# One load of 16 table values in place of 14 on TensorE's sequencer, in the expansion of a graph network kernel

**Trace summary.** The page is one execution under the profiler, slowest core; times in us unless marked ns, Lnnn a source line. Parts: engine busy times, 40 slices in busy tenths (PEclk is TensorE's granted clock), DMA queues, the critical chain, the costliest instruction groups (busy, mean ns, idle before and its releaser), DMA issues.

```text
span 3558.2 us, 55082 instructions
## 1 busy us (share of the span) xinstructions
PE 2329.2 (65%) x11346; PEld 2071.7 (58%) x11347; DVE 2175.6 (61%) x7064; ACT 1134.1 (32%) x3773; POOL 2349.8 (66%) x2372
## 2 busy tenths in 40 slices
PE   3031778776787776777784666887666666666664
PEld 1021677776777775666674656776555555555553
DVE  7896755554555553998785222111677777777776
ACT  0292111111111111111113664111555555545553
POOL 0000777776777776777773777775677777777775
PEclk7555555555555555555555555555778777887777
DMA  7004811111111122676446999886111001111110
GB/s 154 0 1 147 87 52 53 50 52 42 53 50 53 52 58 59 180 213 171 136 148 186 261 264 241 204 200 173 25 25 24 24 24 24 25 24 24 24 23 16
DMA packets 457316, 322.22 MB, mean 91 GB/s; under 512 B 320146, under 2 KB 354447, under 8 KB 457139
## 3 DMA queue, kind: packets, MB, share of 16 engines
q1 hardware_dynamic: 243122, 176.17, 18.4%
q0 software_dynamic: 75328, 76.20, 10.0%
q10 hardware_dynamic: 138688, 68.17, 6.7%
HBM read 191.73 MB, written 136.45 MB: 92 GB/s over the span
## 4 chain that ended last, share of the span: by engine, by line
POOL 35%; issue 19%; DMA 13%; PE 11%; DVE 7%; ACT 2%; SPq 1%; POOLq 1%; ACTq 0%; DVEq 0%
POOL space L511 25%; POOL out_dram L515 11%; DMA space<-t_y,srct_i 6%; PE psum L933 6%; DMA space<-t_h 4%; PE psum L885 3%; DVE space L1374 3%; DVE big L1388 1%; DVE big L1387 1%; DVE work L1385 1%; DMA t_dst<-work 1%; DVE work L1384 1%; DMA space<-t_rel 1%; SPq L474 1%; SPq L472 0%
## 5 line engine op out<-in xcount | busy, mean ns | idle before, releaser
L511 POOL DMA_INDIRECT space<-t_y,srct_i x1176 | 1161.5, 988 | 633.2 <-issue 322.4
L885 PE MATMUL psum<-space 128*128 x4704 | 1089.8, 424 | 0.1
L885 PEld LDWEIGHTS psum<-space 128*128 128x128 f32 x4704 | 1028.7, 330 | 15.4 <-issue 0.2
L1374 DVE TENSOR_SCALAR space<-iota_n,drel,space 128x128 f32<-128x128 f32 x2352 | 642.4, 360 | 522.3 <-PE psum L887 512.4
L659 ACT ACTIVATE space<-psum,space 128x64 f32<-128x64 f32 x1176 | 257.4, 330 | 1362.8 <-PE psum L887 1362.7
L511 POOL DMA_INDIRECT big<-t_xr,lst x392 | 389.1, 993 | 177.2 <-issue 133.0
L515 POOL DMA_INDIRECT out_dram<-scr,lst x392 | 411.6, 1050 | 140.8 <-issue 118.3
L511 POOL DMA_INDIRECT space<-t_dst,lst x392 | 380.3, 970 | 119.4 <-issue 119.4
L933 PE MATMUL psum<-space 128*128 x1568 | 363.3, 424 | 0.0
L933 PEld LDWEIGHTS psum<-space 128*128 128x128 f32 x1568 | 342.8, 330 | 4.9
L961 PE MATMUL psum<-rhs,work 128*128 128x144 f32 x784 | 244.6, 409 | 146.6 <-ACT work L746 146.6
(11 more groups left out here) (373 smaller groups left out, 2896.3 us busy)
## 6 DMA issues: line engine op xcount, KB each, us to landing
t_y<-space ACTq DMA_DIRECT2D x147, 256.0 KB, 2.3
space<-t_h SPq DMA_DIRECT2D x113, 256.0 KB, 2.9
work<-t_y SPq DMA_DIRECT2D x98, 256.0 KB, 2.9
space<-t_rel SPq DMA_DIRECT2D x112, 224.0 KB, 3.9
space<-t_y,srct_i POOLq DMA_INDIRECT x1176, 2.4
t_dst<-space ACTq DMA_DIRECT2D x57, 256.0 KB, 4.3
t_dst<-work ACTq DMA_DIRECT2D x56, 256.0 KB, 4.4
t_y<-space SPq DMA_DIRECT2D x49, 256.0 KB, 2.1
```

Of the source, the lines that this page charges most:

```text
L511: pool.indirect_dma_start(out=dst_ap, out_offset=None, in_=table, in_offset=bass.IndirectOffsetOnAxis(ap=idx, axis=0)).then_inc(s, 16)
L885: T.matmul(acc[:, bass.ds(off[B + i], D)], hotf[m][:, i * P:(i + 1) * P], ring_w[:, bass.ds(off[i], D)], start=False, stop=False)
L1374: v.tensor_scalar(hotf[m][:, i * P:(i + 1) * P], iota_n[:, :], drel[:, c:c + 1], wst[:, c:c + 1], ALU.is_equal, ALU.mult).then_inc(s.hot, 1)
```

**Starting point.**

| | us |
|---|---|
| median of 3 runs (3560.88 to 3561.18) | 3561.13 |
| the profiled execution | 3560.0 |
| its span, first to last instruction | 3558.2 |
| expansion, PE's first step to its last | 1950.9 to 2483.2 |

**Reference program.**

```python
h = jnp.maximum(_layernorm(x, axis=-1), 0.0)
x = x + _L0_gnn_ref(h, edge_weight, edge_index)      # 3 x: segment_sum(x[src] * w, dst)
h = jnp.maximum(_layernorm(x, axis=-1), 0.0)
x = x + _L1_gnn_ref(h, edge_index, edge_attr_16, ...)
# in _L1: feat = concat([x[src], edge_weights, x[dst]]); scores, softmax over the edges of a src,
#         msg = segment_sum(alpha * lin_x[dst], src); GRU update of x by msg
```

**Change tried.** In the expansion the load at L924 takes 16 values of the row, the first 16, where it took 14. Values 14 and 15 go into two further registers which no instruction reads. Nothing else differs: the instructions of every engine stand in the same number and order as before, one of PE's table loads has 16 destinations where it had 14.

```diff
             with pe.Fori(0, NQ // 4) as u:
                 for m in range(4):
                     t = 4 * u + m
-                    _, off = nc.values_load_multi_w_load_instructions(steps_t[0:1, bass.ds(ROW * t, 2 * B)], engines=(PEE,),
+                    _, off = nc.values_load_multi_w_load_instructions(steps_t[0:1, bass.ds(ROW * t, 2 * B + 2)], engines=(PEE,),
                                                                       min_val=0, max_val=IDLE, skip_runtime_bounds_check_because=COUNTED)
                     _, ends = nc.values_load_multi_w_load_instructions(steps_t[0:1, bass.ds(ROW * t + 18, 2)], engines=(PEE,),
                                                                        min_val=0, max_val=IDLE, skip_runtime_bounds_check_because=COUNTED)
```

**Effect.** New time over old: 0.9975, so close to no change.

| | median us | runs | against the kernel before |
|---|---|---|---|
| this kernel | 3549.34 | 7 (3545.93 to 3551.75) | 0.9975 (0.9965 to 0.9984) |
| kernel before, beside it | 3560.88 | 7 (3552.59 to 3561.31) | |
| this kernel, second comparison | 3542.65 | 9 | 0.9968 (0.9958 to 0.9978) |
| kernel before, beside it | 3553.84 | 24 | |
| the kernel before, in a later comparison | 3555.28 | 10 | 1.0016 (1.0005 to 1.0027) |

By the ratios the change makes the kernel 0.25 to 0.32% faster, 9 to 11 us; the two pairs of medians lie 11.5 and 11.2 us apart. The last two lines are a caution: the unchanged kernel against itself came out 0.16% slower, with an interval that leaves out 1. A ratio here can be off by that much, more than its own interval says.

What follows compares the result with a forecast made beforehand. PE's sequencer, with its table loads, was taken to bound the expansion from 2199 us. 65 x 0.229 = 14.9 us, less 0.5 for stores, rounded to 14, gives 3561.1 to 3547 us; range 3539 to 3559.

Steps and rivals of the forecast that it cites:

- The load's price: L924, expansion from 2199 us: 16 values take 1.106 us where 14 take 1.335, 0.229 us less per load.
- The guess behind it: Table loads: a read fetches four neighbouring values or one; 16 values are four reads, 14 are five.
- The rule set against the change: Trainium skill: about 200 ns a register, so two more registers add 0.4 us a step, 26 us in all.
- On the path: Expansion from 2199 us: L924 sets PE's pace in 66 steps, 65 x 0.229 = 14.9 us; earlier steps wait for data.
- The step: PE's step in the expansion from 2199 us falls from 4.32 to 4.09 us.
- Stores that follow PE: ACT's stores from 2199 us fall in with PE's 4.09 us step, backlog some 1.8 us, costing 0.5 us once.
- The rule "more backlog, shorter interval": ACT's stores: one issued 2.10 us behind its copy was followed after 3.92 us, one 0.63 behind after 4.83.
- Rival B: ACT's stores keep 4.33 us and set the pace; only stretches without backlog gain, 5.5 us together; chance 0.22.
- Pool's cover: Before the attention Pool idles 24.11 us for the last store, hiding up to 24 us of gain; 10 us expected after.
- The sum: Whole kernel: 14.9 - 0.5 = 14.4, rounded to 14 us less; chance 0.58.
- Rivals C and D: 65 steps. C: cost per value, 8.6 us slower, chance 0.07; D: L926 stretches instead, 0 to -3 us, 0.13.

Runs made afterwards that it cites:

- extra1: Changed kernel plus an unused one-value load between PE's two loads; the load is absent from the trace, so the program is the changed kernel's; 3543.42 us (0.9972).
- second4: Kernel before, 14-value load kept, with PE's second load taking four values (16 to 19) in place of two; 3544.26 us, ratio 0.9977.
- sync4_20: PE's one load of 20 values, second load dropped, plus SyncE's one load of four values in place of two single ones; 3541.94 us (0.9963 against kernel before).

**Why the prediction was right, and where it was not.**

- **The load's price: right.** 0.229 us less was read off the sweeps' rows, and the floor is 1.102 now. The guess behind it, a read for four neighbouring values or for one, gave about the right jump for 15 values (0.24, 0.27 expected) and the right size for 20; the one read of four values is longer (0.330) than the 0.28 guessed. The rule set against the change, a cost by the register, falls as well: 15 values cost 0.47 us more than 16.
- **On the path, in 66 steps only: right.** Where the first 46 steps end (2199.8) they did not move, and the experiments that added or took reads of PE end them between 2198.6 and 2205.9, with 2199.0 and 2203.1 for the kernel before.
- **The step: right in size (4.09 expected, 4.06 to 4.09 in three profiles), wrong in what sets it in two of them.** I wrote that SyncE's load of node rows "has landed two steps ahead" and so is no bound. In the kernel before it had landed 5.8 us ahead (1.3 steps); that lead was built up while PE was slower than SyncE's chain. At 4.08 PE is about as fast as the chain, the lead is not built up, and PE's idle time ahead of 53 steps, 33.2 us, ends with node rows. In the same execution the stretch of the loads, which I had kept in the sum, all but vanished: the two loads' means fell from 1.67 and 0.70 us to 1.15 and 0.59, and of these 0.63 us only 0.23 are the floor's. So 0.4 us of stretch went, and since the step fell by 0.24 alone, as much waiting came. That the two cancel so closely is luck as far as my sum goes; I had neither in it. In `extra1`, which is the same program, and in `second4` the picture is the one predicted, stretched loads and hardly any waiting, with steps of 4.09 and 4.07.
- **Stores that follow PE: right, for a reason that is not borne out as it stands.** They settled near a backlog of 2.2 us (1.8 was expected) in the profile after and mostly at none in `second4`, at the same pace. The rule "more backlog, shorter interval" was read from a few intervals; over 64 stores of the profile before the correlation is -0.2, in the profile after -0.1. What fits better is the part behind it: in the profile after and in `second4` the stores that share more of their flight with node rows take longer (correlations 0.76 and 0.94 over 32 stores each, flights counted from 0.9 us after the issue), but in the profile before it is 0.3, and in `second4` the index loads correlate as well (0.91). So the cause of a long store is not shown. The medians from issue to landing were 4.1 us in the first profile of before, 3.3 in the second, 3.5 in `second4` and 3.8 in the profile after. Rival B, stores that keep 4.33 us, is out.
- **Pool's cover: right for this change.** 24.1 us of waiting became 12.95 (10 were expected), then 0.3 in `sync4_20`, where it became the bound.
- **The sum: too large.** 14 us were forecast, and 14.8 is what the stage gained between the two profiles. The runs show 9 to 11 by the ratios. The term that was mis-sized is, as far as two profiles can tell, the step of before: 4.32 is one of two patterns of the same program, 4.21 the other, and 65 x (4.21 - 4.07) = 9.1 us is what is left against the second. It is not shown that the medians go by it, as the two profiled executions took 3560.0 and 3560.74 us. Rivals C and D are out: the floor fell, and so did the step.

Open is what picks the pattern of an execution, with backlog or without, before and after the change, and how often each occurs; it would need many profiles of one program.

**What to carry to other kernels.**

Round a table's rows so that a sequencer's load covers whole groups of four values: 15 values cost more than 20, and 14 as much. Where a loop's bound is a sequencer, look at the next chain (here the node rows, then Pool's gathers) for how close behind it runs, since a lead that a slow engine lets another build up is no margin once the engine is faster. And profile a kernel twice before a small gain is priced: the steps of two executions of one program differed by half the effect, and three executions of the changed one gave two answers to what holds the step.

**What the runs showed that I had not expected.**

- A table load's time depends on where in the step a store falls: 14 values took from 1.33 to 2.5 us, and stores issued 1.6 us later moved the stretch to the next load.
- Two patterns of one program, 4.21 and 4.32 us a step, differing in the stores' backlog; and two of the changed one, both near 4.08, differing in whether node rows or stretched loads hold PE.
- A table load whose value nobody uses is not in the trace (`extra1`).
